# A new order of all steps, with a dummy activation, split constants and one bias step on another engine

## The edit

A dummy activation on one element (`table`) is added to ScalarE's steps. The four selector matrices are made in two steps of two, and the matmul of the late bias waits for both. The small subtraction that yields the low part of the biases moves from GpSimd to VectorE. The five engine lists are all written anew; the lists of the first and last steps are shown here.

```diff
 ACT_ORDER = """
-brow.0 bias.0 const.0 centre.0.0 norm.0 centre.1.0 whi.0.1 xhi.0.0 norm.1 whi.1.1 xhi.1.0 whi.1.2 whi.2.2 whi.2.1
...
-silu.1.0 silu.0.1 hhi.1.1 whi.25.0 hhi.1.2 whi.27.0 whi.26.0 whi.28.0 hhi.1.3 hhi.0.4 silu.1.1 whi.30.0 silu.0.2
-whi.31.0 whi.29.0 hhi.0.5 whi.32.0 hhi.1.4 silu.1.2 whi.34.0 hhi.1.5 xhi.0.3 xhi.1.3 whi.33.0 silu.0.3 silu.1.3
-hhi.0.6 mean.0 hhi.1.6 mean.1 lastoff.0 out.0.1 lastoff.1 out.1.1
+brow.0 const.0 bias.0 centre.0.0 norm.0 centre.1.0 table.0 xhi.0.0 norm.1 whi.0.1 xhi.1.0 whi.1.1 whi.1.2 whi.2.1
...
+silu.0.3 mean.1 mean.0 hhi.0.6 silu.1.3 hhi.1.6 lastoff.0 out.0.1 lastoff.1 out.1.1
 """
 DVE_ORDER = """
-fill.8 eps.0 stats.0 stats.1 wlo.0.1 xlo.0.0 xlo.1.0 rope.0.0 klo.0 qlo.0.0 rope.0.1 rope.1.0 qlo.0.1 max.0 max.1 rope.0.2
...
-hmul.0.3 gbias.1 hlo.0.6 ubias.1 hmul.1.3 hlo.1.6 bstat.0.3 off.0.3 back.0.3 bstat.1.3 off.1.3 back.1.3
+fill.8 eps.0 stats.0 stats.1 bias.0 xlo.0.0 wlo.0.1 xlo.1.0 rope.0.0 qlo.0.0 klo.0 rope.1.0 rope.0.1 qlo.0.1 max.0
...
+gbias.0 xlo.1.3 hmul.0.3 ubias.1 hlo.0.6 gbias.1 hmul.1.3 bstat.0.3 off.0.3 hlo.1.6 back.0.3 bstat.1.3 off.1.3
+back.1.3
 """
 PE_ORDER = """
-warm.16 warm.17 lntr.0.0 warm.18 warm.19 heads.0.0 lntr.1.0 heads.0.1 heads.0.2 heads.1.0 heads.0.3 heads.1.3
-heads.0.4 heads.0.5 heads.1.1 heads.0.6 ktr.0 heads.1.2 qtr.0.0 heads.0.7 heads.0.8 scores.0 scores.1 heads.1.4
...
-u.1.10 d.1.5 htr.1.2 lntr.0.3 d.1.6 d.1.8 u.0.12 u.0.13 u.0.14 g.0.12 g.0.13 u.0.15 lntr.1.3 g.0.14 g.0.15 g.1.12
-g.1.13 g.1.14 g.1.15 u.1.12 htr.0.3 u.1.13 u.1.14 u.1.15 d.0.9 d.0.10 htr.1.3 d.0.11 d.1.9 d.1.10 d.1.11
+warm.15 warm.16 warm.17 warm.18 lntr.1.0 warm.19 heads.0.0 heads.0.1 heads.0.2 heads.1.0 heads.1.1 heads.1.2 heads.0.3
+heads.0.4 heads.0.5 ktr.0 heads.0.6 qtr.0.0 heads.1.3 heads.0.7 heads.0.8 scores.0 scores.1 qtr.0.1 heads.1.4 shift.0
...
+lntr.0.3 d.1.6 d.1.8 g.0.12 u.0.12 u.0.13 u.0.14 u.0.15 lntr.1.3 g.0.13 g.0.14 g.0.15 u.1.12 u.1.13 g.1.12 g.1.13
+u.1.14 u.1.15 htr.0.3 g.1.14 g.1.15 d.0.9 d.0.10 d.0.11 htr.1.3 d.1.9 d.1.10 d.1.11
 """
...
-            def bias_rest():
-                pool.wait_ge(bias_sign, 1)
-                pool.tensor_tensor(brow[0:2 * NB, :], braw[0:2 * NB, :], brow[0:2 * NB, :].bitcast(F32),
-                                   ALU.add).then_inc(bias_done, 1)
...
             def constants(i):
 
                 act.wait_ge(s_x[0], 16)
-                for j in range(NB):
+                for j in (2 * i, 2 * i + 1):
                     ins = act.activation(bsel[j], cf[:, C_ROWS + j:C_ROWS + j + 1].broadcast_to([P, P]), ACT.Copy)
                 ins.then_inc(bsel_done, 1)
...
+            def table():
+
+                act.wait_ge(*FILL[(8, 0)])
+                act.activation(spare[0:1, :], zeros[0:1, 0:1].bitcast(F32), ACT.Copy)
...
+            def bias_rest():
+                dve.wait_ge(bias_sign, 1)
+                dve.tensor_tensor(brow[0:2 * NB, :], braw[0:2 * NB, :], brow[0:2 * NB, :].bitcast(F32),
+                                  ALU.add).then_inc(bias_done, 1)
...
             def bias(bank, which, done, t):
-                pe.wait_ge(bsel_done, 1)
+                pe.wait_ge(bsel_done, 2)
                 pe.wait_ge(bias_done, 1)
```

More of the change, by code:

```diff
@@ L77 @@
 SP_ORDER = """
-x.0 x.1 w.0.0 w.1.0 w.2.0 w.3.0 w.4.0 w.5.0 w.6.0 w.7.0 w.8.0 w.10.0 w.11.0 w.9.0 w.12.0 w.15.0 w.14.0 lp.0 w.13.0
-w.16.0 w.17.0 w.18.0 late.0 w.19.0 w.20.0 w.22.0 w.21.0 w.24.0 w.26.0 w.25.0 w.23.0 w.27.0 w.28.0 w.30.0 w.31.0 w.29.0
-w.32.0 w.34.0 w.33.0 out.0.0 out.1.0
+x.0 x.1 w.0.0 w.1.0 w.2.0 w.3.0 w.4.0 w.7.0 w.6.0 w.5.0 lp.0 w.8.0 w.10.0 w.9.0 w.11.0 w.12.0 w.14.0 w.16.0 w.13.0
+w.18.0 w.15.0 w.17.0 w.20.0 w.19.0 w.21.0 w.24.0 w.22.0 w.25.0 w.23.0 w.28.0 late.0 w.26.0 w.27.0 w.29.0 w.32.0 w.30.0
@@ L81 @@
+w.31.0 w.34.0 w.33.0 out.0.0 out.1.0
 """
 ACT_ORDER = """
-brow.0 bias.0 const.0 centre.0.0 norm.0 centre.1.0 whi.0.1 xhi.0.0 norm.1 whi.1.1 xhi.1.0 whi.1.2 whi.2.2 whi.2.1
-qhi.0.0 khi.0 whi.3.0 kkeep.0 qkeep.0.0 qhi.0.1 qhi.1.0 whi.4.0 evac.0 khi.1 exp.0 qkeep.0.1 qhi.0.2 exp.1 phi.0
-qkeep.0.2 qhi.1.1 exp.2 phi.1 qkeep.0.3 exp.3 phi.2 kkeep.1 exp.4 phi.3 exp.5 qkeep.1.0 phi.4 phi.5 exp.6 exp.7
-qkeep.1.1 phi.6 exp.8 phi.7 whi.10.0 exp.9 phi.8 exp.10 phi.9 evac.1 chi.0 qkeep.1.2 phi.10 exp.11 whi.11.0 orders.0
@@ L93 @@
-whi.31.0 whi.29.0 hhi.0.5 whi.32.0 hhi.1.4 silu.1.2 whi.34.0 hhi.1.5 xhi.0.3 xhi.1.3 whi.33.0 silu.0.3 silu.1.3
-hhi.0.6 mean.0 hhi.1.6 mean.1 lastoff.0 out.0.1 lastoff.1 out.1.1
+brow.0 const.0 bias.0 centre.0.0 norm.0 centre.1.0 table.0 xhi.0.0 norm.1 whi.0.1 xhi.1.0 whi.1.1 whi.1.2 whi.2.1
+khi.0 qhi.0.0 whi.2.2 whi.3.0 kkeep.0 qkeep.0.0 qhi.0.1 evac.0 whi.4.0 qkeep.0.1 exp.0 khi.1 exp.1 qkeep.0.2 qhi.0.2
+qhi.1.0 phi.0 exp.2 phi.1 exp.3 qhi.1.1 phi.2 qkeep.0.3 exp.4 phi.3 exp.5 phi.4 kkeep.1 phi.5 exp.6 qkeep.1.0 exp.7
@@ new lines @@
+phi.6 exp.8 phi.7 qkeep.1.1 const.1 exp.9 evac.1 phi.8 exp.10 phi.9 chi.0 orders.0 exp.11 exp.12 phi.10 qhi.1.2
+whi.10.0 exp.13 qkeep.1.2 qkeep.1.3 off.0.0 phi.11 exp.14 phi.12 exp.15 xhi.0.1 square.0.1 phi.13 exp.16 phi.14
+whi.12.0 phi.15 exp.17 exp.18 phi.16 whi.14.0 phi.17 rexp.0 exp.19 exp.20 whi.11.0 phi.18 hhi.0.0 phi.19 whi.16.0
+exp.21 whi.13.0 phi.20 off.0.1 phi.21 exp.22 exp.23 xhi.0.2 phi.22 whi.15.0 phi.23 whi.18.0 chi.1 whi.17.0 silu.0.0
+whi.19.0 hhi.0.1 off.1.0 square.1.1 xhi.1.1 whi.20.0 rexp.1 whi.21.0 hhi.1.0 hhi.0.2 whi.24.0 off.1.1 whi.22.0 xhi.1.2
@@ L95 @@
+hhi.0.3 whi.23.0 whi.25.0 silu.0.1 hhi.1.1 hhi.1.2 whi.26.0 whi.28.0 silu.1.0 whi.29.0 whi.27.0 whi.32.0 hhi.1.3
+hhi.0.4 whi.30.0 silu.1.1 silu.0.2 hhi.0.5 whi.31.0 silu.1.2 hhi.1.4 whi.34.0 hhi.1.5 xhi.0.3 whi.33.0 xhi.1.3
+silu.0.3 mean.1 mean.0 hhi.0.6 silu.1.3 hhi.1.6 lastoff.0 out.0.1 lastoff.1 out.1.1
 """
 DVE_ORDER = """
-fill.8 eps.0 stats.0 stats.1 wlo.0.1 xlo.0.0 xlo.1.0 rope.0.0 klo.0 qlo.0.0 rope.0.1 rope.1.0 qlo.0.1 max.0 max.1 rope.0.2
-klo.1 rope.1.1 max.2 qlo.0.2 max.3 qlo.1.0 plo.0 qlo.1.1 plo.1 max.4 plo.2 max.5 ctx.0.0 plo.3 max.6 max.7 plo.4 plo.5
@@ L100 @@
[L100 to L104, removed]
@@ L105 @@
-powers.1.0 powers.1.1 hlo.1.1 hmul.1.0 hmul.0.1 hlo.1.2 hlo.0.4 hlo.1.3 hmul.0.2 hmul.1.1 hlo.0.5 hlo.1.4 bstat.0.2
-off.0.2 hmul.1.2 back.0.2 hlo.1.5 xlo.0.3 bstat.1.2 off.1.2 back.1.2 fstat.1.3 fstat.0.3 xlo.1.3 ubias.0 gbias.0
-hmul.0.3 gbias.1 hlo.0.6 ubias.1 hmul.1.3 hlo.1.6 bstat.0.3 off.0.3 back.0.3 bstat.1.3 off.1.3 back.1.3
+fill.8 eps.0 stats.0 stats.1 bias.0 xlo.0.0 wlo.0.1 xlo.1.0 rope.0.0 qlo.0.0 klo.0 rope.1.0 rope.0.1 qlo.0.1 max.0
+max.1 rope.0.2 rope.1.1 max.2 qlo.0.2 max.3 qlo.1.0 plo.0 klo.1 plo.1 max.4 max.5 plo.2 ctx.0.0 plo.3 max.6 max.7
@@ new lines @@
+qlo.1.1 plo.4 plo.5 ctx.0.1 max.8 plo.6 ctx.0.2 max.9 plo.7 max.10 ctx.0.3 plo.8 max.11 max.12 clo.0 rope.1.2 plo.9
+max.13 qlo.1.2 plo.10 bstat.0.0 max.14 max.15 back.0.0 plo.11 plo.12 max.16 xlo.0.1 ctx.1.0 plo.13 max.17 plo.14
+max.18 plo.15 route.0.0 fvar.0.1 max.19 max.20 plo.16 plo.17 route.0.1 max.21 ctx.1.1 hlo.0.0 plo.18 plo.19 bstat.0.1
+max.22 max.23 back.0.1 plo.20 plo.21 xlo.0.2 fstat.0.2 plo.22 plo.23 ctx.1.2 ctx.1.3 powers.0.0 clo.1 powers.0.1
+bstat.1.0 back.1.0 hlo.0.1 hmul.0.0 fvar.1.1 xlo.1.1 route.1.0 route.1.1 hlo.1.0 hlo.0.2 bstat.1.1 back.1.1 fstat.1.2
@@ L108 @@
+xlo.1.2 hlo.0.3 powers.1.0 powers.1.1 hlo.1.1 hlo.1.2 hmul.1.0 hmul.0.1 hlo.0.4 hmul.1.1 hlo.1.3 hmul.0.2 hlo.0.5
+hlo.1.4 bstat.0.2 hmul.1.2 off.0.2 back.0.2 hlo.1.5 xlo.0.3 bstat.1.2 off.1.2 back.1.2 fstat.1.3 fstat.0.3 ubias.0
+gbias.0 xlo.1.3 hmul.0.3 ubias.1 hlo.0.6 gbias.1 hmul.1.3 bstat.0.3 off.0.3 hlo.1.6 back.0.3 bstat.1.3 off.1.3
+back.1.3
 """
 POOL_ORDER = """
-fill.3 fill.0 ident.0 fill.4 fill.2 tri.0 fill.5 fill.1 rsf.0.0 bias.0 rsf.1.0 whi.0.2 wlo.0.2 wlo.1.1 wlo.1.2 wlo.2.1
-wlo.2.2 wlo.3.2 fill.6 wlo.3.1 whi.5.0 vparts.0 whi.6.0 wlo.4.2 wlo.4.1 wlo.6.2 wlo.6.1 wlo.5.1 fill.7 whi.7.0 whi.8.0
@@ L113 @@
[L113 to L117, removed]
+fill.3 fill.0 ident.0 fill.4 fill.5 fill.2 tri.0 fill.7 rsf.0.0 fill.1 rsf.1.0 whi.0.2 wlo.0.2 wlo.1.1 wlo.1.2 wlo.2.1
@@ new lines @@
+orders.0 wlo.2.2 wlo.3.1 wlo.3.2 fill.6 vparts.0 wlo.4.1 wlo.4.2 whi.6.0 wlo.6.1 whi.5.0 wlo.6.2 whi.8.0 wlo.8.2
+wlo.5.2 wlo.5.1 whi.7.0 wlo.7.1 wlo.7.2 wlo.8.1 vparts.1 whi.9.0 rsb.0.0 wlo.10.1 wlo.10.2 wlo.9.1 wlo.9.2 wlo.12.1
+wlo.12.2 rsf.0.1 wlo.14.1 wlo.14.2 wlo.11.1 wlo.11.2 rsb.0.1 wlo.13.1 wlo.16.2 wlo.16.1 wlo.15.1 wlo.15.2 rsf.0.2
+wlo.17.1 wlo.17.2 rsb.1.0 wlo.18.1 wlo.19.2 rsf.1.1 wlo.18.2 wlo.20.2 wlo.20.1 wlo.19.1 wlo.21.2 wlo.21.1 rsb.1.1
+wlo.22.1 rsf.1.2 wlo.24.1 wlo.24.2 wlo.23.1 wlo.22.2 wlo.25.1 wlo.25.2 wlo.23.2 wlo.26.2 wlo.26.1 wlo.28.1 wlo.28.2
@@ L118 @@
+wlo.29.2 wlo.27.1 wlo.32.1 wlo.32.2 wlo.27.2 wlo.30.1 wlo.30.2 wlo.31.2 wlo.31.1 wlo.29.1 rsb.0.2 wlo.34.2 wlo.34.1
 rsb.1.2 rsf.0.3 wlo.33.1 rsf.1.3 wlo.33.2 rsb.0.3 rsb.1.3
@@ L121 @@
 PE_ORDER = """
-warm.0 warm.1 warm.2 warm.3 warm.4 warm.5 warm.6 warm.7 warm.8 warm.9 warm.10 warm.11 warm.12 warm.13 warm.14 warm.15
```

(37 more changed lines are left out.)

## What the kernel has to compute

```python
# 1 attention: 32 query heads, 8 kv heads, head_dim 16, rope, causal, softmax
qkv = x @ w_qkv.T + b_qkv
q, k = rope(q), rope(k)
probs = softmax(where(causal, q @ k.T / 16, -inf))
out = (probs @ v) @ w_dense.T + b_dense
# 2 experts of rank 8: top 2 of 28
base = x @ base_W.T
h = (x @ lora_A) * (2 * gate_full)      # gate_full: softmax of the top two logits, scattered
out = base + h @ lora_B
# 3 Taylor-like orders, and a gated FFN of width 1248
delta = x @ gate_w.T - local_point
out = up @ local_approx.T + sum_m(delta**m / m! * up @ fuse[m].T)   # up = x @ up_w.T, m = 1..6
out += (silu(x @ ffn_gate.T) * (x @ ffn_up.T)) @ ffn_down.T
# 4 gated FFN of width 512 with biases
out = (silu(x @ w1.T + b1) * (x @ w2.T + b2)) @ w3.T + b3
```

## Where the time went without the edit

| what | us |
|---|---|
| median of 3 runs (lowest, highest) | 160.4 (159.85, 161.92) |
| profiled execution, its own time | 160.52 |
| span of the profiled core (all cores) | 158.8 (157.5 to 158.8) |
| TensorE busy | 149.0 (94%) |
| TensorE weight load busy | 126.7 (80%) |
| GpSimd busy | 109.8 (69%) |
| VectorE busy | 101.6 (64%) |
| ScalarE busy | 99.2 (62%) |

### Its profile

How to read it: one execution, slowest core, us unless ns; L and a number is a source line. 1 busy time by engine, 2 the same in 40 slices (tenths; PEclk the granted TensorE clock), 3 DMA queues, 4 the chain that set the end, 5 groups by cost and what they waited for, 6 DMA issues and landing times.

```text
span 158.8 us, 3078 instructions; the slowest of 8 cores (157.5 to 158.8 us)
## 1 busy us (share of the span) xinstructions
PE 149.0 (94%) x1032; PEld 126.7 (80%) x1032; DVE 101.6 (64%) x239; ACT 99.2 (62%) x178; POOL 109.8 (69%) x117
## 2 busy tenths in 40 slices
PE   6859999999989998999999999999999999999980
PEld 4649998898879787888887878888888877878970
DVE  1534899999999999978827550920205136865594
ACT  0978899899999999839748433906057542035221
POOL 7968999999888679687495970634955989235011
PEclk9999999999999999999999999999999999999999
DMA  4896770725704742593533092080078270000013
GB/s 135 149 331 195 149 240 13 213 58 151 232 15 144 169 160 59 171 329 121 142 124 132 13 298 89 0 249 20 0 211 267 78 231 9 0 0 0 0 34 103
DMA packets 6222, 19.99 MB, mean 126 GB/s; under 512 B 696, under 2 KB 1336, under 8 KB 6208
## 3 DMA queue, kind: packets, MB, share of 16 engines
q1 hardware_dynamic: 5904, 19.52, 41.6%
q10 hardware_dynamic: 304, 0.28, 0.6%
HBM read 19.27 MB, written 0.52 MB: 125 GB/s over the span
## 4 chain that ended last, share of the span: by engine, by line
PE 72%; DMA 9%; DVE 8%; ACT 5%; issue 2%; SPq 1%; POOL 1%; DVEq 0%; ACTq 0%
PE bank L974 27%; PE bank L1111 15%; PE bank L336 10%; PE bank L960 9%; DMA weights_raw<-w 9%; PE bank L1072 3%; PE bank L1032 2%; PE bank L1029 2%; DVE minus_max L750 2%; PE bank L342 1%; ACT probs L581 1%; PE bank L1176 1%; PE bank L1041 1%; ACT weights_hi_lo L488 1%; DVE stats_and_eps L787 1%
## 5 line engine op out<-in xcount | busy, mean ns | idle before, releaser
L450 POOL TENSOR_TENSOR weights_hi_lo<-weights_raw,weights_hi_lo 128x512 fp32r<-128x512 f32 x68 | 86.5, 1296 | 25.6 <-ACT weights_hi_lo L488 25.3
L974 PE MATMUL bank<-weights_hi_lo,xT_hi_lo 128*128 128x512 f32 x192 | 49.8, 400 | 0.0
L974 PEld LDWEIGHTS bank<-weights_hi_lo,xT_hi_lo 128*128 128x128 f32 x192 | 34.7, 188 | 7.6 <-ACT xT_hi_lo L526 0.6
L488 ACT ACTIVATE weights_hi_lo<-weights_raw 128x1024 fp32r<-128x1024 f32 (+1 forms) x32 | 30.7, 981 | 14.6 <-DMA weights_raw<-w 7.6
L1111 PE MATMUL bank<-weights_hi_lo,hT_hi_lo 128*128 128x512 f32 (+2 forms) x114 | 30.3, 401 | 0.0
L960 PE MATMUL bank<-weights_hi_lo,xT_hi_lo 128*128 128x256 f32 (+1 forms) x168 | 25.5, 286 | 1.2 <-ACT xT_hi_lo L526 1.2
L960 PEld LDWEIGHTS bank<-weights_hi_lo,xT_hi_lo 128*128 128x128 f32 x168 | 22.5, 189 | 2.8 <-ACT xT_hi_lo L526 1.9
L1111 PEld LDWEIGHTS bank<-weights_hi_lo,hT_hi_lo 128*128 128x128 f32 (+2 forms) x114 | 20.5, 189 | 4.2 <-ACT hT_hi_lo L615 0.2
L866 DVE TENSOR_TENSOR hT_hi_lo<-bank,hT_hi_lo 128x512 fp32r<-128x512 f32 (+3 forms) x14 | 8.2, 593 | 18.8 <-ACT hT_hi_lo L615 18.2
L750 DVE TENSOR_REDUCE minus_max<-bank 128x2 fp32r<-128x512 f32 (+1 forms) x24 | 16.2, 684 | 0.4 <-PE bank L1032 0.3
L755 DVE TENSOR_TENSOR probs_lo<-bank,probs_hi 128x512 f16<-128x512 f32 x24 | 16.2, 683 | 0.2
(11 more groups left out here) (144 smaller groups left out, 223.5 us busy)
## 6 DMA issues: line engine op xcount, KB each, us to landing
weights_raw<-w SPq DMA_DIRECT2D x34, 512.0 KB, 4.7
late_rows<-rows SPq DMA_DIRECT2D x1, 512.0 KB, 7.8
x_and_constants<-first SPq DMA_DIRECT2D x1, 308.0 KB, 3.4
x<-x SPq DMA_DIRECT2D x1, 256.0 KB, 3.6
weights_raw<-w SPq DMA_DIRECT2D x1, 256.0 KB, 4.7
out<-x_normed SPq DMA_DIRECT2D x2, 128.0 KB, 1.8
out<-x_normed ACTq DMA_DIRECT2D x2, 128.0 KB, 1.8
local_point<-rows SPq DMA_DIRECT2D x1, 64.0 KB, 4.1
```

The source lines that it names most:

```text
L450: pool.tensor_tensor(lo, full, hi, ALU.subtract).then_inc(w_lo["pool"], 1)
L488: act.activation(hi, full, ACT.Copy).then_inc(w_hi["act"], 1)
L974: ins = pe.matmul(bank, xT[t][:, a, k * P:(k + 1) * P], weight(name, k, b), start=s == 0 and k == 0 and b == 0, stop=final and s == 3 and ...
```

## On the chip

New time over old: 1.0074, so slower.

The changed kernel is slower, by less than one per cent. Against the kernel before, its time is 1.0074 times as long (95% interval 1.004 to 1.0109; medians 161.86 and 160.44 us). Measured again beside the last experiment it came to 1.0036 (1.0016 to 1.0056; medians 160.61 and 159.93 us). By the ratios that is 1.2 us lost in the first measurement and 0.6 us in the second; the two intervals overlap only between 1.004 and 1.0056. Left out of every ratio and mean are executions over 1.5 per cent above the fastest of their kernel: three at about 176 us, in which the cores of one die show a lower granted clock, and one at 161.8 us of the kernel with the start alone changed.

A forecast was written before the change was run, and what follows sets the result against it. It took VectorE, ScalarE and GpSimd as nearly full in the attention, VectorE setting the pace, and TensorE as always busy from 100 us. 160.4 - 1.0 + 0.6 - 0.5 = 159.5 us, range 157.3 to 161.7 us.

The forecast's parts named there:

- the start: Before the attention: tile 1's transpose no longer queues behind the split at 12.02 us, first rotation earlier; minus 1.0 us.
- the body: Attention and the TensorE-bound stretch: each engine's work stays the same, small gaps close; minus 0.5 us.
- the tail: Last steps: TensorE has nothing to cover the 0.60 us copy behind the last transposes of h; plus 0.6 us.
- The table load: ScalarE's first steps: the 1.28 us load stays at 4.25 us behind x, as the dummy activation is not first.
- strongest way to the slower side: Saturated attention: reordered loads reach a split late, all engines wait 2 to 3 us for one landing; 162 us.

The follow-up runs named there:

- the last experiment: The changed kernel with ScalarE's split of pair 16 moved four steps later: 161.45 us, 1.0088 times the kernel before.

## Looking back

### Why the prediction was wrong

The prediction was 159.5 us, a little faster, with a range up to 161.7 us. The kernel came out slower, with a median of 161.86 us, at 1.0074 times the kernel before (1.004 to 1.0109), and at 1.0036 (1.0016 to 1.0056) when measured again.

The main cause is the new order of the last steps. Tile 1's last transposes now stand behind all of tile 0's last product, so TensorE waits for ScalarE's copy of them with nothing else to do. In the trace of the changed kernel TensorE's next matmul starts 1.02 us after the last transpose, which is 0.91 us more than the usual distance, on all eight cores. With the last steps alone put back in the old order the kernel took 159.83 us, a ratio to the kernel before of 0.9982 (0.9967 to 0.9996). From the fourth block's transposes to the final step it took 22.62 us, as against 23.64 us in the changed kernel and 22.48 us in the kernel before.

The sum of the prediction had three terms: minus 1.0 us for the start, minus 0.5 for the body, plus 0.6 for the tail. The start's term missed by the most, and all three missed to the same side.

- **The start, forecast at minus 1.0 us.** The first half of the mechanism held: VectorE's first rotation came 0.85 us earlier. The step that failed is the one from there to the kernel's time. With the new start alone, and everything behind it as before, the final step came 1.01 us earlier on the mean of the cores of one execution, but the time was 159.66 us, a ratio of 0.9989 (0.9952 to 1.0025), which is 0.2 us gained and uncertain by 0.6 us either way. The time is that of the slowest core. Over the runs the mean of the spans fell by 0.87 us (157.93 to 157.06) and the slowest core's only by 0.21 (158.37 to 158.16). In the kernel before, the slowest core lies 0.42 to 0.45 us above the mean; in every kernel with the new start it lies 0.76 to 1.50 us above. Where this scatter comes from stays open. That each core now stands alone with the landing of its own weights is not shown: in the changed kernel the first rotation spreads from 11.61 to 12.66 us over the cores, but before it spread from 12.65 to 13.78, no less.
- **The body, forecast at minus 0.5 us for small gaps closed.** It gave nothing that can be measured. The kernel with the old tail but the new start, middle and loads took 159.83 us, and the one with the new start alone 159.66 us, or 0.9982 and 0.9989 times the kernel before. In the changed kernel's trace TensorE's lead in work grew from 0.75 us at 20 us to 1.55 at 49 us, and was down to 0.48 at 140 us. TensorE waited for tile 0's residual of the second block ahead of the third block's transposes, 0.9 us on three cores and 1.1 us on five. The steps of tile 1's attention were drawn forward and tile 0's second block was not: the third block's transposes start at 62.16 us, as against 62.06 before and 61.06 with the start alone changed. No run moved that one step, so what it is worth is not shown.
- **The tail, forecast at plus 0.6 us.** The mechanism was right, the size was not: it cost 1.02 us in the traces and 0.9 us by the times. The forecast took only the duration of the copy. What TensorE waits for is the whole way, from the last transpose through the copy to the next matmul. The transposes issue from 149.96 us, the copy runs from 150.66 for 0.60 us, and the matmul starts at 151.31. The copy itself agrees with the Trainium skill, "ScalarE: Activation LUTs", section "What ACT_TABLE_LOAD costs": for immediate scale and bias it gives 186 ns + 0.833 ns per element, an estimate of 0.61 us for 512 elements, where the trace has 0.60.
- **The table load, said to stay behind x.** This was wrong, though no term of the sum stood for it. It moved from 4.25 to 1.40 us. The reasoning looked at the dummy activation, which runs at 7.39 us and loads nothing, and missed that another activation had become the first. Before, the first one is the bias's rounded part, and the trace shows a separate wait instruction on ScalarE ahead of the load, from 2.09 us for 2.12 us, on two semaphores. Now the first one is a selector matrix with a single wait, which rides on the activation itself: the load runs at 1.40 us, the activation at 3.73, where the first one ran at 5.54 before. The load's 1.28 us agrees with the same section of the Trainium skill, "ScalarE: Activation LUTs", which gives 1283 ns. How much of the earlier rotation is due to the load's new place, and how much to the order of the splits, no run separates: the two went together in every kernel with the new start.

With the measured sizes the sum has the right sign: minus 0.2 us for the start, about minus 0.1 for the body with its loads, and plus 0.9 for the tail make plus 0.6 us, where the second measurement of the changed kernel had 1.0036, or 0.6 us. The first two of these are smaller than their intervals.

The prediction's strongest way to the slower side was a late landing of weights, at 162 us. The first measurement came near that time, but not by that way as far as the runs show.

What stays open is why the first measurement of the changed kernel came out at 1.0074 and the second at 1.0036. The first had the wider scatter, with its slowest core 1.50 us above the mean, not 0.76. In its profiled execution three cores waited for the landing of pair 16 (1.17, 0.44 and 0.12 us), in the second one two (0.69 and 0.24). With pair 13 ahead of pair 16 on the load queue such a wait was 0.05 us at most, but with the old tail and the queue left alone there was none either, in one profiled execution each; the waits come and go. The swap gave 1.0041 (1.0008 to 1.0074), no different from the changed kernel run again, and with the old tail it gave 0.9987 against 0.9982. Splitting pair 16 four steps later moved the wait to pair 13, up to 1.28 us, and made the kernel slower, 1.0088 (1.0054 to 1.0121). So late weights are not shown to be part of the loss.

### What to carry to other kernels

At the end of a program, price a wait by the whole way from the last issue on one engine to the first on the other, and keep a piece of independent work behind every transpose that a copy must follow. A lead won early is only worth what the last engine that is always busy still has of it: here TensorE was 1.55 us of work ahead at 49 us and 0.48 ahead at 140 us, and the step that the third block waited for had come no earlier. Where the metric is the slowest of several cores, read a gain on all of them: 0.87 us on the mean of the spans was 0.21 us on the slowest.

### What the runs showed of the hardware

In these traces a table load starts ahead of its activation's own wait but behind waits that are separate instructions. In the changed kernel it starts at 1.40 to 1.44 us on all eight cores, while the activation behind it starts at 3.73 us on core 3; before, it starts at 3.66 to 4.66 us. At a later change of function in the kernel before (core 1) it came without any further pause: the activation ahead of it ended at 72.88 us, the load ran from 72.90 for 1.28 us, and the next activation started at 74.19. The Trainium skill, "ScalarE: Activation LUTs", section "What ACT_TABLE_LOAD costs", adds a drain of about 1380 ns to the load at every switch, which would make 2.66 us; the switch measured here cost 1.31 us, from the end of one activation to the start of the next. The granted clock was 2.4 GHz (1.00 in the rows) on all cores, in the kernel before and in the changed one, from 10 us until the last matmul had run, so from there on the clock explains none of the difference.
